# Edge keys of a graph transformer layer broadcast from one SBUF partition instead of from memory

**Trace summary.** How to read it: one execution, slowest core, us unless ns; L and a number is a source line. 1 busy time by engine, 2 the same in 40 slices (tenths; PEclk the granted TensorE clock), 3 DMA queues, 4 the chain that set the end, 5 groups by cost and what they waited for, 6 DMA issues and landing times.

```text
span 496.3 us, 7478 instructions
## 1 busy us (share of the span) xinstructions
PE 484.8 (98%) x2674; PEld 451.2 (91%) x2674; DVE 350.2 (71%) x845; ACT 242.2 (49%) x419; POOL 122.9 (25%) x143
## 2 busy tenths in 40 slices
PE   7799999999999999999999999999999999999996
PEld 5799999999999887999999999999998888888885
DVE  3789966666626229878878696968776794487285
ACT  1644333333323334786757585766755452144170
POOL 4026677777767720000000000000000000040100
PEclk9799999999999999999999999999999999999999
DMA  7667867757554472422222323224236834301363
GB/s 228 262 223 220 242 186 174 177 167 184 151 144 144 128 276 85 128 80 92 85 85 86 107 90 102 85 86 165 90 129 225 326 127 128 127 1 43 117 266 127
DMA packets 27641, 73.05 MB, mean 147 GB/s; under 512 B 6242, under 2 KB 10946, under 8 KB 27476
## 3 DMA queue, kind: packets, MB, share of 16 engines
q1 hardware_dynamic: 21396, 63.72, 40.3%
q0 software_dynamic: 4800, 7.45, 4.5%
q10 hardware_dynamic: 1408, 1.40, 0.8%
HBM read 68.52 MB, written 4.03 MB: 146 GB/s over the span
## 4 chain that ended last, share of the span: by engine, by line
PE 95%; DVE 1%; ACTq 1%; issue 1%; DMA 1%; ACT 0%; DVEq 0%
PE PS L1140 36%; PE PS L1150 26%; PE PS L1145 18%; PE PS L1251 3%; PE PS L1241 3%; PE PS L1231 3%; PE PS L1128 2%; PE PS L1379 1%; DMA U<-x 1%; PE PS L1383 1%; DVE U L1116 1%; PE PS L1363 1%; ACTq L483 0%; ACTq L484 0%; PE PS L1260 0%
## 5 line engine op out<-in xcount | busy, mean ns | idle before, releaser
L778 DVE TENSOR_TENSOR w_lo<-raw,w_hi 128x1024 fp32r<-128x1024 f32 x86 | 104.8, 1221 | 45.1 <-ACT w_hi L453 44.8
L453 ACT ACTIVATE w_hi<-raw 128x1024 fp32r<-128x1024 f32 x87 | 91.9, 1058 | 72.8 <-PE PS L1150 52.0
L412 POOL DMA_INDIRECT table<-evalue,where x96 | 103.4, 1078 | 42.9 <-issue 24.7
L1140 PE MATMUL PS<-xT_hi,w_hi 128*128 128x384 f32 x336 | 67.1, 341 | 1.2 <-issue 1.2
L1145 PE MATMUL PS<-xT_hi,w_lo 128*128 128x384 f32 x336 | 65.0, 334 | 0.0
L1140 PE MATMUL PS<-xT_lo,w_hi 128*128 128x384 f32 x336 | 65.0, 334 | 0.0
L1140 PEld LDWEIGHTS PS<-xT_hi,w_hi 128*128 128x128 f32 x336 | 58.1, 188 | 2.0 <-issue 2.0
L1140 PEld LDWEIGHTS PS<-xT_lo,w_hi 128*128 128x128 f32 x336 | 59.0, 188 | 0.0
L1145 PEld LDWEIGHTS PS<-xT_hi,w_lo 128*128 128x128 f32 x336 | 58.8, 188 | 0.0
L424 POOL DMA_DIRECT2D Q<-rows x1 | 0.6, 557 | 165.4 <-DVE q_lo L883 165.4
L1150 PE MATMUL PS<-w_hi,T_hi 128*128 128x512 f32 x144 | 39.3, 391 | 0.0
(11 more groups left out here) (229 smaller groups left out, 800.8 us busy)
## 6 DMA issues: line engine op xcount, KB each, us to landing
raw<-weights SPq DMA_DIRECT2D x84, 512.0 KB, 3.4
U<-key_dram SPq DMA_DIRECT2D x32, 192.0 KB, 4.2
mask<-weights SPq DMA_DIRECT2D x9, 512.0 KB, 5.4
table<-Q POOLq DMA_DIRECT2D x4, 576.0 KB
V<-conv SPq DMA_DIRECT2D x4, 512.0 KB, 5.4
U<-table POOLq DMA_DIRECT2D x3, 576.0 KB, 7.1
table<-evalue,where POOLq DMA_INDIRECT x96
U<-x POOLq DMA_DIRECT2D x1, 1536.0 KB, 7.8
```

What stands on the lines that cost most here:

```text
L412: pool.indirect_dma_start(tables[k % STREAMS], bass.IndirectOffsetOnAxis(ap=where[:, k:k + 1], axis=0), evalue[:, k:k + 1], None, bounds_c ...
L453: act.activation(w_hi[slot][:], raw[slot][:], ACT.Copy).then_inc(hi_ready[slot], 1)
L778: dve.tensor_tensor(w_lo[slot][:], raw[slot][:], w_hi[slot][:].bitcast(F32), ALU.subtract).then_inc(lo_ready[slot], 1)
L1140: pe.matmul(o, w_hi[slot][:, k * P:(k + 1) * P], src[part][:, k, :], start=(k == 0 and part == 0), stop=False)
```

**Starting point.**

| what | value |
|---|---|
| time, median of 3 executions | 496.57 us (496.06 to 500.55) |
| profiled execution: time / span of the core | 498.09 us / 496.3 us |
| TensorE (PE) busy | 484.8 us, 98% of the span |
| VectorE (DVE) busy | 350.2 us, 71% |
| ScalarE (ACT) busy | 242.2 us, 49% |
| GpSimd (POOL) busy | 122.9 us, 25% |
| queue q1 (weights, keys and the rest of SyncE's and others' hardware transfers) | 21396 packets, 63.72 MB, 40.3% of 16 engines' span |
| chain that ended last | PE 95%, DVE 1%, DMA 1% |

**Task.**

```python
def _build_mask(edge_index, edge_type, edge_type_weights, dtype):
    src, dst = (edge_index[0], edge_index[1])
    w = jax.nn.softplus(edge_type_weights)
    mask = jnp.full((N, N), -jnp.inf, dtype=dtype)
    mask = mask.at[src, dst].set(w[edge_type - 1])
    ...
q = x @ wq.T + bq
k = x @ wk.T + bk
v = x @ wv.T + bv
q2 = (q @ wiq.T + biq).reshape(N, H, D).transpose(1, 0, 2)
...
scores = jnp.einsum('hnd,hmd->hnm', q2, k2) * scale + mask[None]
attn = jax.nn.softmax(scores, axis=-1)
```

**Change tried.** The edge rows arrive as 32 rows of 384 keys, one partition for each job, instead of 96 rows of 128. The keys are computed there, and each broadcast reads its job's row from that one SBUF partition, with a step of 0 over the 128 targets. The tensor in memory, its store and the semaphore of the store are gone; the broadcasts wait for the computation itself.

```diff
--- before.py
+++ after.py
@@ -104,7 +104,6 @@
         def sem(name):
             return ctx.enter_context(nc.semaphore(name))
 
-        key_dram = nc.dram_tensor("key_dram", [CH, P], F32, kind="Internal").ap()
         tables = [nc.dram_tensor(f"table{g}", [N * N, 1], F32, kind="Internal").ap() for g in range(STREAMS)]
 
 
@@ -153,9 +152,9 @@
         ew_t = sb("ew_t", [P, 8], F32)
 
         v2f = V2[:].rearrange("p k n -> p (k n)")
-        erow_i = v2f[0:CH, 0:2 * P].bitcast(I32)
-        erow = v2f[0:CH, 2 * P:4 * P]
-        ecol_i = v2f[:, 4 * P:4 * P + 3 * CH].bitcast(I32)
+        erow_i = v2f[0:STEPS, 0:2 * CJ * P].bitcast(I32)
+        erow = v2f[0:STEPS, 2304:2304 + 2 * CJ * P]
+        ecol_i = v2f[:, 2016:2016 + 3 * CH].bitcast(I32)
         v2_rows = v2f.rearrange("p (t d) -> p t d", t=NT)
         ecol = v2f[:, 1536:1536 + 3 * CH]
         ekey = v2f[:, 1824:1824 + CH]
@@ -215,7 +214,6 @@
         ew_in = sem("ew_in")
         edges_in = sem("edges_in")
         x_in = [[sem(f"x_in{t}{c}") for c in range(2)] for t in range(NT)]
-        key_out = sem("key_out")
         key_calc = sem("key_calc")
         key_in = [sem(f"key_in{s}") for s in range(2)]
         prep = sem("prep")
@@ -329,15 +327,15 @@
                     load_weights(*A_USES[a], weights[a])
                 k, s = a - 3, (a - 3) % 2
 
-                sp.wait_ge(key_out, 16)
+                sp.wait_ge(key_calc, 1)
                 sp.wait_ge(xt_done, NT)
                 sp.wait_ge(where_ready, k + 1)
                 sp.dma_start(key_row[:, s, :],
-                             key_dram[k * CJ:k * CJ + CJ, :].rearrange("c e -> (c e)").partition_broadcast(P)
+                             erow[k:k + 1, 0:CJ * P].unsqueeze(1).broadcast_to([1, P, CJ * P])
                              ).then_inc(key_in[s], 16)
             sp.wait_ge(where_ready, FIRST)
             sp.dma_start(key_row[:, 1, :],
-                         key_dram[(FIRST - 1) * CJ:FIRST * CJ, :].rearrange("c e -> (c e)").partition_broadcast(P)
+                         erow[FIRST - 1:FIRST, 0:CJ * P].unsqueeze(1).broadcast_to([1, P, CJ * P])
                          ).then_inc(key_in[1], 16)
             for r in range(JOBS):
                 load_weights(*slot_use(r), weights[32 + r])
@@ -399,8 +397,6 @@
                 pool.dma_start(tables[g].rearrange("(t p n) o -> p t (n o)", t=NT, p=P),
                                blank[1]).then_inc(scattered[g], 16)
 
-            pool.wait_ge(key_calc, 1)
-            pool.dma_start(key_dram, erow[:, 0:P]).then_inc(key_out, 16)
 
             pool.wait_ge(blank_ready, 3)
             pool.dma_start(tables[0].rearrange("(t p n) o -> p t (n o)", t=NT, p=P),
@@ -788,7 +784,8 @@
             dve.tensor_copy(erow, erow_i).then_inc(prep, 1)
             dve.tensor_copy(ecol[:], ecol_i).then_inc(prep, 1)
             dve.wait_ge(prep, 5)
-            dve.scalar_tensor_tensor(out=erow[:, 0:P], in0=erow[:, 0:P], scalar=float(N), in1=erow[:, P:2 * P],
+            dve.scalar_tensor_tensor(out=erow[:, 0:CJ * P], in0=erow[:, 0:CJ * P], scalar=float(N),
+                                     in1=erow[:, CJ * P:2 * CJ * P],
                                      op0=ALU.mult, op1=ALU.add).then_inc(key_calc, 1)
             split_weights(*A_USES[1])
 
@@ -1440,7 +1437,7 @@
         "bias_cols": np.concatenate([a[n].reshape(KB, P) for n in names]).T,
         "rows": np.stack([a["gnn_bo"], a["mix_bo"], a["ffn_base_b"]]),
         "edge_weights": a["gnn_edge_type_weights"],
-        "edge_rows": np.concatenate(edges[:2], axis=1),
+        "edge_rows": np.concatenate([e.reshape(STEPS, CJ * P) for e in edges[:2]], axis=1),
         "edge_cols": np.concatenate([e.T for e in edges], axis=1),
         "consts": consts,
     }
```

**Outcome.** The edit cost 22.5% of the run time.

The changed kernel takes 610.67 us (607.46 to 616.38, 10 executions) against 498.02 us before on the same chips: ratio 1.225, 95% interval 1.220 to 1.231. The profiled execution took 606.08 us, its span is 604.3 us against 496.3.

The account below looks back on a forecast made before the run. The prediction took broadcasts read from one partition, one after another, to set the first stage's pace instead of TensorE. Its sum was 496.6 + 168 (later last landing) - 12.5 (TensorE's lead) = about 652, say 650 us, range 495 to 695.

Parts of the forecast that it names:

- hidden before, exposed after: First stage, 32 jobs: broadcasts landing in 4.2 us were hidden; at 9.05 us against 4.16 us a job they set VectorE's step.
- what the weights in the same queue add: First stage: weights queued behind the broadcasts could add 524 kB at 348 GB/s, 1.5 us a job, or 48 us.
- what was removed: Store of the keys and its wait: first broadcast could go at 24.4 instead of 27.1 us; gain 0 to 0.5 us.
- The wider rows: VectorE's key work, wider rows on fewer partitions: grows by under 1 us, which does not reach the end.
- the rate: Broadcast reads from one partition: bounded by one DMA engine's 21.7 GB/s, so 196.6 kB take 9.05 us.
- this term: Last broadcast of the first stage: lands at 314 us instead of 146, 168 us later.
- the prediction's own sum: Last landing of the first stage's broadcasts: 24.4 + 32 x 9.05 = 314 us.
- what is given back: End of the first stage: TensorE may be three jobs ahead of VectorE, which returns 3 x 4.16 = 12.5 us.
- The rival: Broadcast reads: partition serves at no less than half memory's rate, time stays at 496.5 us; chance of within 1% was 0.28.
- the allowance of two jobs: First stage, two row buffers: a broadcast landing inside 2 x 4.16 us was to leave the time at 496.5 us.
- a time that the prediction had left empty: Whole kernel: the forecast lay in two lumps, near 496 us and 590 to 695 us.

**Why the prediction was right, and where its sizes were off.**

**The main cause, shown.** All 128 rows of a broadcast are read out of one SBUF partition, and that read delivers 27.3 GB/s: 196.6 kB take 7.20 us, while TensorE needs 4.16 us for a job. The keys of 32 jobs therefore set the pace of the stage. The last broadcast lands at 256.5 us instead of 146.9, the last comparison starts at 264.6 instead of 153.6, 111.0 us later, and the span grew by 108.0. With everything else of the change kept and the rows broadcast from memory again, the kernel took 499.95 us, the same as before within the interval (ratio 0.999 to 1.008).

**The limit belongs to neighbouring partitions together.** With four copies of each row in neighbouring partitions the step was still 6.25 us and the time 577.74 us (one execution). With the same four copies four partitions apart six jobs in a row took 3.58 us each, the stage kept TensorE's pace, and the time was 513.55 us. The Trainium skill, "SBUF — State Buffer", section "Door 1: The DMA port swizzle", says that four neighbouring partitions, with the four that lie 32 higher, share one of 16 DMA ports of about 27.2 GB/s. The 27.3 GB/s of this trace agree; the 31.4 GB/s of the four neighbours stand above that figure, and there the measurement decides. No run here reads partitions that lie 32 apart.

**Right: hidden before, exposed after.** The prediction said that the broadcasts were hidden behind TensorE's 4.16 us per job, and that a broadcast much longer than a job would, with only two row buffers, set the step of VectorE and through the weight splits that of TensorE. That is what the trace shows: the step became 7.20 us, VectorE's waits for keys went from 2.2 to 132.2 us, and TensorE stood 55.3 us for low parts that VectorE split late. With half the rows of each broadcast from the partition and half from memory, the mean step was 3.79 us instead of 7.27 and the last comparison came at 156.7 us. A cost of each job that does not shrink with the bytes read from the partition can then be at most 2 x 3.79 - 7.27 = 0.3 us (an estimate). This also bounds what the weights in the same queue add; the prediction had allowed 1.5 us a job for them.

**Right: what was removed gained nothing.** The store of the keys is gone and the first broadcast was issued at 21.6 us instead of 27.1, yet the first comparison came at 32.0 instead of 31.4 us. The wider rows cost VectorE 0.54 + 0.55 us where it had been 0.28 + 0.29.

**Mis-sized: the rate.** The prediction took one DMA engine's 21.7 GB/s as a bound for what one partition delivers, hence 9.05 us for a broadcast. The mean over 28 jobs is 7.27 us. Over 32 jobs that is 57 us, nearly the whole error of this term: with 7.27 in place of 9.05 the prediction's own sum puts the last landing at 24.4 + 32 x 7.27 = 257.0 us, and it was at 256.5. Nothing in the traces ties the rate of one engine to that of one partition, so it is luck that the bound came this near.

**Wrong: what is given back.** TensorE's lead of three jobs over VectorE was to return 12.5 us at the end. TensorE did use up its lead: it had finished the first stage at 242.4 us, 260.29 - 17.87, before VectorE's last comparisons. But the second stage's first weight tile is issued only behind the last broadcast, at 246.52 us, so TensorE had to wait for it. In the kernel before, TensorE still had 12 us of the first stage to do when that tile was issued, and the tile was in use 5.9 us later and not 12.7:

```profile
142.27 15.40 SPq L319 DMA_DIRECT2D raw<-weights  x6
...
148.21 1.06 ACT L453 ACTIVATE w_hi<-raw 128x1024 fp32r<-128x1024 f32 x1 [5.65 <-DMA raw<-weights]
...
154.26 1.55 PE L1150 MATMUL PS<-w_hi,T_hi 128*128 128x512 f32 x6
```

TensorE starts the second stage at 260.29 instead of 154.26 us, so of a last landing that is 109.6 us late only 3.6 us are given back. The two errors had opposite signs, which brought the sum nearer than its terms: 650 us were forecast and 610.67 came. The stated range also spans 200 us.

**The rival's condition held, and its time did not.** The other way in the prediction was that the partition serves all engines at half of memory's rate or more, that the broadcast lands within two jobs (8.3 us), and that the time stays at 496.5 us. From memory 192 KB landed in 4.2 us, 46.8 GB/s; half is 23.4, and the partition gave 27.3. The time rose all the same. The flaw is the allowance of two jobs: two broadcasts are under way at once and share the source, so each has the source for one job's time, 4.16 us. One of 7.20 us is too long and lands after 13.0. A broadcast of between 4.16 and 8.3 us therefore gives a time that the prediction had left empty, between 496 and 590 us: with four neighbouring copies it was 577.74 us.

**Not foreseen: the scatters.** With the four copies four partitions apart the broadcasts kept up with TensorE, and the kernel was still 16.1 us slower than before. GpSimd's chain of 96 scatters ended 15.8 us later, VectorE waited 24.7 us instead of 7.7 for the tables that they fill, and TensorE stood once for 16.2 us behind it. With half the rows from memory the kernel was 21.8 us slower, with the same stop of 16.4 us. In the changed kernel this chain is late too (278.6 us instead of 172.8), but the stage around it is as late. What exactly holds the scatters up beside reads from SBUF was not isolated.

**What to carry to other kernels.**

A broadcast by DMA costs its destination bytes at the source too: the row's bytes times 128, divided by the rate at which its partition is read, against the time of the step that should hide it. Buffers that run ahead do not lengthen that time when all of them are filled from the same source. One SBUF row gave 27.3 GB/s here, one row in memory landed the same 192 KB in 4.2 us; a trip through memory that the path hides is cheaper than a source in one partition. A slow transfer on shared queues also delays everything behind it, so look at the landing times of the neighbours (here the scatters and the weight tiles, 11.9 us instead of 4.9) before counting the transfer as hidden.

**What the runs showed of the hardware beyond expectation.**

- The four neighbouring copies were read at 31.4 GB/s and the single partition at 27.3. The runs with four sources used fewer engines: q1 has 21396 - 21012 = 384 packets less, 12 for each of 32 broadcasts. The Trainium skill, "DMA: Bandwidth & Descriptors", section "Why a DMA increments its semaphore by 16 and not by 1", says that the outermost sizes of the two sides set how many engines take part, and that each posts one completion; four engines instead of 16 fits the 12 packets. Neither run isolates whether the fewer engines or the more partitions gave the 1.15.
- If it was four engines, they were enough for 192 KB in 3.58 us beside the weights, once their sources lay four partitions apart.
- Reads that wait count as busy time of the DMA engines: 0.86 of the time at 104 GB/s, against 0.71 at 177 GB/s before.
- Issuing a broadcast held SyncE for a median of 2.03 us (up to 3.89) in the changed kernel, and 0.33 before.
